# A fused attention stack: seven items of context work that begin at scan step 12 instead of step 2

**Trace summary.** How to read it: one execution, slowest core, us unless ns; L and a number is a source line. 1 busy time by engine, 2 the same in 40 slices (tenths; PEclk the granted TensorE clock), 3 DMA queues, 4 the chain that set the end, 5 groups by cost and what they waited for, 6 DMA issues and landing times.

```text
span 519.7 us, 9547 instructions; the slowest of 8 cores (511.1 to 519.7 us)
## 1 busy us (share of the span) xinstructions
PE 456.9 (88%) x3765; PEld 256.3 (49%) x3765; DVE 196.3 (38%) x575; ACT 158.9 (31%) x631; POOL 28.2 (5%) x60
## 2 busy tenths in 40 slices
PE   1386799999999999999999999999878878689987
PEld 0143455554545544445545454465445534348776
DVE  2546544022441521241523054403454772532522
ACT  1012123622235322335223623462250024026020
POOL 2108100000000000000000000000000000000000
PEclk9998799999999999999999999999996998989999
DMA  4393410000100020100010020000100100000000
GB/s 111 94 258 120 120 22 0 1 3 1 32 1 1 16 61 1 33 1 1 21 41 1 2 47 16 1 2 1 32 0 2 30 1 1 1 2 1 0 7 6
DMA packets 24388, 14.23 MB, mean 27 GB/s; under 512 B 20786, under 2 KB 23346, under 8 KB 24082
## 3 DMA queue, kind: packets, MB, share of 16 engines
q1 hardware_dynamic: 24056, 12.89, 9.5%
q10 hardware_dynamic: 288, 0.73, 0.5%
HBM read 10.19 MB, written 3.42 MB: 26 GB/s over the span
## 4 chain that ended last, share of the span: by engine, by line
PE 75%; DVE 12%; ACT 5%; issue 4%; DMA 3%; POOL 1%; SPq 0%; DVEq 0%; ACTq 0%; POOLq 0%
PE bank L863 73%; DVE negmax L1457 2%; DMA residual<-in_x 2%; ACT probs L1227 1%; ACT L1248 1%; DVE parts L1276 1%; ACT L1227 1%; PE bank L1098 1%; POOL rstd L847 1%; DMA parts_dram<-parts 1%; PE bank L895 1%; DMA L_queries<-parts_dram 1%; DVE parts L1278 1%; ACT probs_left L1227 1%; DVE projected L1279 1%
## 5 line engine op out<-in xcount | busy, mean ns | idle before, releaser
L863 PE MATMUL bank<-warm_columns,warm_weights 128*128 128x512 bf16 (+2 forms) x997 | 246.5, 313 | 5.4 <-ACT probs L1227 3.2
L863 PEld LDWEIGHTS bank<-states_and_inputs,params 128*65 128x65 f32 x1022 | 101.7, 137 | 125.4 <-ACT states_and_inputs L1248 115.4
L1248 ACT ACTIVATE states_and_inputs<-bank 64x1 f32<-64x1 f32 x511 | 83.9, 164 | 207.6 <-PE bank L863 207.5
L863 PE MATMUL bank<-states_and_inputs,params 128*65 128x1 f32 x1022 | 140.4, 206 | 1.1 <-ACT states_and_inputs L1248 0.9
L863 PEld LDWEIGHTS bank<-warm_columns,warm_weights 128*128 128x128 bf16 x997 | 90.2, 114 | 16.4 <-issue 7.9
L1457 DVE TENSOR_REDUCE negmax<-bank 128x2 f32<-128x320 f32 (+4 forms) x100 | 53.5, 548 | 58.5 <-PE bank L863 58.3
L1227 ACT ACTIVATE probs<-bank 128x512 f32<-128x512 f32 x64 | 37.1, 596 | 27.8 <-PE bank L863 27.3
L847 POOL TENSOR_TENSOR rstd<-rstd 128x1 f32<-128x1 f32 (+2 forms) x19 | 11.3, 592 | 439.3 <-DVE rstd L1321 439.3
L1473 DVE COPY attended<-bank 128x512 f32<-128x512 f32 (+1 forms) x10 | 5.8, 585 | 61.9 <-PE bank L863 61.9
L863 PE MATMUL bank<-L_queries,L_keys 102*128 102x128 bf16 (+4 forms) x224 | 24.2, 253 | 2.9 <-DVE L_queries L1412 1.9
L863 PE MATMUL bank<-L_keys,L_queries 96*128 96x160 bf16 (+2 forms) x96 | 24.9, 333 | 2.1 <-DVE negmax L1457 1.0
(11 more groups left out here) (170 smaller groups left out, 421.1 us busy)
## 6 DMA issues: line engine op xcount, KB each, us to landing
params<-in_params SPq DMA_DIRECT2D x1, 2125.0 KB, 16.7
parts_dram<-parts SPq DMA_DIRECT2D x10, 192.0 KB, 2.2
params<-in_params SPq DMA_DIRECT2D x1, 1670.0 KB, 11.1
L2S_keys<-parts_dram SPq DMA_DIRECT2D x8, 96.0 KB
parts_dram<-parts SPq DMA_DIRECT2D x3, 240.0 KB, 3.9
consts<-in_consts SPq DMA_DIRECT2D x1, 672.0 KB, 17.6
parts_dram<-parts SPq DMA_DIRECT2D x1, 576.0 KB, 3.1
L_queries<-parts_dram SPq DMA_DIRECT2D x1, 576.0 KB
```

The costliest lines, as they stand in the source:

```text
L863: return nc.tensor.matmul(out, lhsT, rhs, start=start, stop=stop, skip_group_check=True)
L1248: nc.scalar.activation(ZU[0:S, t:t + 1], SCAN[0:S, t:t + 1], ACT.Silu).then_inc(silu_ready, 1)
```

**Old kernel.**

| what | value |
|---|---|
| time, median of 3 runs | 521.58 us (521.19 to 523.64) |
| span of the profiled execution (slowest core, core 0; time of that core) | 519.7 us |
| spans of the 8 cores in it | 511.1 to 519.7 us |
| PE busy | 456.9 us (88%) |
| DVE busy | 196.3 us (38%) |
| ACT busy | 158.9 us (31%) |
| POOL busy | 28.2 us (5%) |
| chain that ended last, core 0 | PE 75%, DVE 12%, ACT 5% |
| first scan product of core 0 / of core 4 | 45.43 us / 43.66 us |
| scan step of core 0, from product to product (47.27 to 47.80 us) | 0.53 us |
| scan step of core 0 at 56.91 to 57.58 us | 0.67 us |
| granted clock of core 0 at 53 to 59 us / 61 to 73 us | 0.50 / 1.00 |
| TensorE's wait for VectorE's copy of L1 values, cores 0 to 7 | 5.4, 1.1, 1.3, 0.3, 2.3, 0.2, 2.3, 2.3 us |

**Reference program.**

```python
def step(s, u_t):
    s = jax.nn.silu(s @ A.T) + u_t
    return (s, s)
_, states = jax.lax.scan(step, jnp.zeros((builder_state.shape[0], S), U.dtype), U.transpose(1, 0, 2))
ssm_out = jnp.einsum('tbs,sh->bth', states, Cmat)
...
x = _L1_xattn_ref(x, ctx_1024, ...)   # queries from x, keys and values from the context
x = _L2_xattn_ref(x, ctx_1024, ...)   # L2S: causal self-attention, L2X: keys and values from the context
x = _L3_xattn_ref(x, ctx_1024, ...)   # keys and values from the context
```

**Change tried.** The start steps of the seven items go from 2, 5, 8, 11, 14, 17, 20 to 12, 15, 18, 21, 24, 27, 30. Nothing else is touched; the later items still begin at step 130.

```diff
-    aside_work = [(2 + 3 * i if i < 7 else 130 + 4 * (i - 7) + (60 if i > 10 else 0), item)
+    aside_work = [(12 + 3 * i if i < 7 else 130 + 4 * (i - 7) + (60 if i > 10 else 0), item)
                   for i, item in enumerate(context_work)]
```

**Outcome.** Slower: a run takes 0.62% more time than it did.

The changed kernel took 525.38 us (median of 20 runs, 521.79 to 527.27) against 522.02 us for the kernel before in the same runs: a ratio of 1.0062, 95% interval 1.0045 to 1.008. It is slower by 0.6%.

A forecast was written before the change was run, and what follows sets the result against it. The scan's TensorE-ScalarE chain was taken as the bound. Core 0 summed to 515.6 us, core 5 to 516.3 + 1.8 + 1.4 = 519.5; between them, 2 us off the measured 521.58 gave 519.5 us, range 515.5 to 523.0.

The forecast's parts named there:

- most of the wait of 5.43 us for the L1 values goes: On core 0, TensorE's wait at the left-over L1 values shrinks to 0.9 us, a gain of 4.5 us.
- cores which start the scan earlier would wait about 2 us against GpSimd's fill: At step 18 on these cores: about 2 us of wait, as much as or more than they had.
- L2X's split collides with the first maximum: At steps 24 to 27, L2X's keys beside L0's maxima: about 1.4 us of new wait on every core.
- perhaps 1 us of lower clock: On core 0, a further gain of perhaps 1 us, beside the 4.5 us from the shorter wait.
- the strongest way to a slower time: New waits also bring the lower clock on core 5, 523.0 us; slower by over 0.5% was given 0.12.
- the sum: Core 0's forecast end: 519.7 - 4.5 - 1.0 + 1.4 = 515.6 us.

**Why the prediction was wrong.**

The forecast was 519.5 us, slightly faster, in a range from 515.5 to 523.0 us. The kernel took 525.38 us, 0.6% over the kernel before.

The main cause of the outcome: with L2X's keys at scan step 24, their split (1.9 us on VectorE, 60.25 to 62.12 us on core 0) is ahead of the reduction of L0's first maximum, TensorE stands idle for 1.34 us at step 27, and its granted clock then falls to 1.2 GHz, on the slowest core for 27 us. Scan steps 28 to 65 took 26.8 us there instead of 20.3 us. With the same delay filled with products of zeros, so that TensorE works while it waits, the clock stayed up behind it on all cores, and the kernel took 520.43 us, 0.9969 of the time before; with the L2X items put ahead of the maxima, so that there is no delay, it took 519.7 us (0.9943); with the L2X items alone moved it took 528.53 us (1.0118).

Point by point:

- That most of the wait of 5.43 us for the L1 values goes, with 0.9 us left on core 0: right. It measured 0.97 us, and steps 1 to 24 of core 0 took 14.1 us instead of 19.0 us.
- That cores which start the scan earlier would wait about 2 us against GpSimd's fill: too much. The other cores of the changed kernel waited 0 to 1.0 us; they would have lost less by that step than was put down. Only with the delay at step 27 filled did two cores wait 2.1 us.
- That L2X's split collides with the first maximum and costs 1.4 us at step 27 on every core: right as a wait, 1.34 us on core 0, 1.3 us on six others and 0.8 us on core 4.
- That the clock would be a gain on core 0 ("perhaps 1 us of lower clock"), while a lower clock behind the new waits was only the strongest way to a slower time, on one core, with 523.0 us as its end: this is the step that failed. A low clock of 10 to 27 us came on all eight cores, on seven of them behind the wait at step 27, on core 4 from the wait at step 18 on. Core 0 was forecast at 515.6 us and came out at 525.2 us. Of the 9.6 us between, 6.5 us are the slower steps 28 to 65 behind the wait, a term that the sum did not have; 2.3 us are the longer part after the scan, which no run here ties to the change.

What the trace of the kernel before did show: on all six cores on which TensorE waited 1.1 us or more for the L1 values, a low stretch of 3 to 7 us began in that wait or within 3 us of its end; on the two that waited 0.3 us and less none did. Two stretches of its core 1, which had waited 1.1 us up to 50.0 us (the granted clock is the third number from the end):

```profile
53.00:55.00 2.00, 2.00 (x14) 1.48 (x13) 1.35 (x4) 0.46 (x3) 0.47 (x1) 0.50 0.83 244
...
57.00:59.00 2.00, 2.00 (x24) 1.08 (x23) 0.75 (x4) 0.58 (x4) 0.00 (x0) 1.00 0.06 13
```

So a low stretch behind a new wait of 1.4 us on every core was the likely case, not the tail. Its size could not be read there: at 0.67 us a step instead of 0.53 us, stretches of 3 to 7 us would have cost some 0.6 to 1.5 us (an estimate from these rows), where core 0 lost 6.5 us. With the wait of 5.43 us went a quarter of the low stretch that now follows 1.34 us. Why it is so much longer here stays open.

On the clock, the Trainium skill ("TensorE: Matmul & The Clock Gate", section "What's actually happening") says that the engine's clock is gated between 1.2 and 2.4 GHz by how busy it has been. The trace agrees on the two levels, 0.50 and 1.00 in the records, and the filled delay shows the tie to idleness: same delay, no idle time, no low stretch. By the profile TensorE was busy throughout 70 to 80 us on core 0 and stayed at 1.2 GHz; what brings the clock back up, the runs do not show.

**What to carry to other kernels.**

When work is moved along a chain with little slack, look for two things at its new place: what it now stands in front of in the queue of each engine, and whether TensorE goes idle there. A pause of 1.3 us was here followed by 10 to 27 us at half the clock, which cost up to five times the pause itself. Where such a pause can't be avoided, products of zeros that last as long as it were cheap here: seven of them, 1.67 us in the trace, brought the changed kernel from 1.0062 to 0.9969 of the time before. And where the slowest of eight cores counts, a wait that is long on one core can be worth less than it looks: core 0 gained 4.9 us in the first 24 steps, four cores gained under 1 us or nothing, while the new wait of 1.3 us stood on seven of the eight.

**What the runs showed of the hardware that was not expected.**

- TensorE stayed at the low clock for up to 27 us although the profile has it busy all the time (10.00 of 10.00 us between 70 and 80 us on core 0 at 0.50). In the kernel before, core 0 was low for 7 us, from within a longer wait to 4.5 us behind its end. The same wait of 1.3 us was followed by 10, 14, 17 and 27 us on different cores of one run, and by under 4 us on three cores of other kernels. Nor does every wait bring one: with the wait at step 18 filled in part, three cores still stood 1.2 us there and stayed at the full clock. What ends the stretch was not tested.
- The cast that met GpSimd's fill took 1.83 us and the copy before 3.18 us, where the same cast of L2X's keys took 0.24 us without a fill beside it; both ended with the fill. How much of it falls on TensorE's path differs from core to core and from run to run: the same early order of the L1 items gave one core of eight a wait over 4 us in the profile of the kernel before, and five of eight where only the L2X items were moved.
